# Expert weights split in chunks between the tiles, and the end of an attention stage reordered

**Trace summary.** One profiled execution on the slowest core, in us unless ns is written; L12 is line 12 of the kernel. 1 busy time (PEld: TensorE's weight loads), 2 busy tenths in 40 slices (PEclk: granted clock), 3 DMA queues, 4 the chain that ended last, 5 costly groups with the idle time before them and its releaser, 6 DMA issues. The chain is left out here.

```text
span 2287.1 us, 35105 instructions
## 1 busy us (share of the span) xinstructions
PE 1919.1 (84%) x12804; PEld 1329.9 (58%) x12804; DVE 1235.8 (54%) x1858; ACT 894.4 (39%) x1536; POOL 1285.2 (56%) x822
## 2 busy tenths in 40 slices
PE   5777549999999999999999937888882899796698
PEld 4666524454444545454545425666662889796698
DVE  5666436655666565666665425665751453542343
ACT  4554324434334342434344304333220555453355
POOL 2333228878878686878788614355350453634633
PEclk9888869999999999999999969889996899998799
DMA  2212221223232222313232240122223233233132
GB/s 100 74 55 73 100 90 38 75 56 84 56 93 56 75 65 65 75 31 97 50 89 51 56 139 27 51 59 67 63 70 120 37 77 87 68 80 114 22 50 43
DMA packets 81461, 158.68 MB, mean 69 GB/s; under 512 B 14352, under 2 KB 63504, under 8 KB 75536
## 3 DMA queue, kind: packets, MB, share of 16 engines
q1 hardware_dynamic: 66752, 138.70, 21.8%
q0 software_dynamic: 14592, 18.40, 4.8%
HBM read 80.91 MB, written 44.17 MB: 55 GB/s over the span
## 5 line engine op out<-in xcount | busy, mean ns | idle before, releaser
L914 ACT ACTIVATE a_pr<-a_pT 128x1024 f32<-128x1024 f32 x256 | 262.1, 1024 | 427.1 <-PE a_pT L737 427.1
L947 POOL TENSOR_TENSOR a_total<-a_total,a_pr 128x1024 f32<-128x1024 f32 x128 | 322.0, 2516 | 148.9 <-ACT a_pr L914 148.6
L819 DVE TENSOR_REDUCE a_row_max<-a_pG 128x2 f32<-128x1024 f32 x256 | 309.1, 1220 | 150.1 <-PE a_pG L711 150.0
L1817 DVE TENSOR_TENSOR c_h_lo<-c_h,c_h_hi 128x256 fp32r<-128x256 f32 x288 | 155.1, 548 | 257.6 <-ACT c_h_hi L1792 257.3
L750 PE MATMUL a_pA<-a_pr,a_v 128*64 128x512 f32 x1024 | 277.1, 619 | 0.1
L1792 ACT ACTIVATE c_h<-c_pU,c_b_c 128x256 f32<-128x256 f32 x288 | 138.4, 481 | 254.8 <-PE c_pU L101 254.8
L99 PE MATMUL c_pU<-c_xT_hi,c_w_lo 128*128 128x256 f32 x576 | 168.6, 293 | 40.2 <-remote 40.2
L99 PE MATMUL c_pY<-c_w_hi,c_h_lo 128*128 128x256 f32 x576 | 164.8, 286 | 30.1 <-DVE c_h_lo L1817 30.1
L928 POOL TENSOR_TENSOR a_by_cos<-a_by_cos,a_swapped 128x1024 f32<-128x1024 f32 x64 | 157.1, 2455 | 46.9 <-DMA a_swapped<-a_by_sin 46.8
L947 POOL TENSOR_TENSOR a_total<-a_pr 128x1024 f32<-128x1024 f32 x64 | 151.8, 2371 | 55.7 <-ACT a_pr L914 55.4
L100 PE MATMUL c_pU<-c_xT_lo,c_w_hi 128*128 128x256 f32 x576 | 164.4, 285 | 0.0
(11 more groups left out here) (243 smaller groups left out, 4532.7 us busy)
## 6 DMA issues: line engine op xcount, KB each, us to landing
a_swapped<-a_by_sin SPq DMA_DIRECT2D x256, 128.0 KB, 2.3
a_inv_by_head<-mid_inverses SPq DMA_DIRECT2D x32, 512.0 KB, 5.8
c_x_t<-mid_rows SPq DMA_DIRECT2D x37, 272.0 KB, 2.8
d_raw<-in_weights SPq DMA_DIRECT2D x4, 2180.0 KB, 9.0
c_raw<-in_weights SPq DMA_DIRECT2D x4, 2180.0 KB, 8.8
mid_latents<-f_c_parts SPq DMA_DIRECT2D x8, 1024.0 KB, 3.9
a_latent_parts<-mid_latents SPq DMA_DIRECT2D x8, 1024.0 KB, 7.1
f_x_t<-in_x SPq DMA_DIRECT2D x8, 512.0 KB, 3.8
```

Of the source, the lines that this page charges most:

```text
L819: nc.vector.reduce_max(row_max[:, u % 2, :, t], pair[:], AX.X).then_inc(read, 1)
L914: nc.scalar.activation(pr[:, n % RP, :, :], pT[:], ACT.Exp, scale=SCALE).then_inc(exp_done, 1)
L947: nc.gpsimd.tensor_tensor(total[:, u % 2, :, :], before, pr[:, n % RP, :, :], ALU.add).then_inc(summed, 1)
L1817: nc.vector.tensor_tensor(h_lo[:, m % RH, :], h[:, m % RH, :], h_hi[:, m % RH, :], ALU.subtract).then_inc(h_lo_done[m % RH], 1)
```

**Starting point.**

| what | value |
|---|---|
| median of the timed runs | 2278.98 us |
| profiled execution, and its span | 2288.77 us, 2287.1 us |
| TensorE busy (whole span) | 84% |
| GpSimd busy; VectorE; ScalarE | 56%; 54%; 39% |
| stage c, from its first issue (SyncE) to the end | 1760.00 to 2287.1 us |
| last y written by VectorE (start of the instruction) | 2279.59 us |
| scatters of y in stage c (two a tile) | 72, so 36 tiles |
| GpSimd, from one id load to the next with a backlog | 10.40 us (1898.12 to 1908.52) |
| weights of one expert, issue to landing | 2180 KB, 9.0 us |
| an x tile, issue to landing (median) | 272 KB, 2.8 us |

**Task.**

```python
x = x + L0_attn(xn) + L0_ffn(xn)
xn = layernorm(x)
# L1 attention: q = elu(x Wq) + 1, k = elu(x Wk) + 1, causal sums of k v, divided by q . sum of k, then Wo
gate = softmax(xt @ Wg + bg); idx = top_k(gate, 2); sel = 1 where chosen
for e in range(8):
    h = relu(xt @ W1[e] + b1[e])
    y = h @ W2[e] + b2[e]
    out = out + sel[:, e:e+1] * y
x = x + L1_attn(xn) + out
```

**Patch.** The weights lose their b1 and b2 columns, which are loaded for all experts at once (b1 on SyncE's queue, b2 on ScalarE's, between the weights of experts 1 and 2). The rest, 4096 columns, is cut in four chunks of 1024. Rings of three hold raw, high and low weights. Expert 0 is split in stage b, by ScalarE and GpSimd, after their last work there; its tiles share memory with two tiles of stage b (`scores`, `own`) that are no longer in use only then or were never at the same place. Expert 1 is split at the start of GpSimd's program in stage c, and expert e + 2 in chunks, one in each tile of expert e: the cast between the id load and the send, the subtraction between the send and the wait for it; a second loop does the chunks that the tiles left. In stage b the rank round moves from step 1 to step 2, `count_tiles` from step 2 to 3, `find_slots` behind the last state addition, and the pad stores behind the last batch's denominators.

```diff
@@ stage b: order of rounds, SyncE, TensorE
         for b in range(B + 1):
             for t in range(NT):
+                if b < B and t == 2:
+                    number("rank", b)
                 if b + 1 < B:
                     number_slot(b + 1, t)
-                if b < B and t == 1:
-                    number("rank", b)
...
                     if b >= 1:
                         invert(b - 1)
+                        if b == B:
+                            end_experts()
                         store(b - 1)
-                    if b == B - 1:
-                        sp.wait_ge(counted, 4)
-                        sp.dma_start(out[T:T + TILE, :].rearrange("(t p) d -> p t d", p=P), pad[:, :, 0:D]).then_inc(padded, 16)
-                        for e in range(NE):
-                            count = sp.value_load(counts[0:1, e:e + 1], min_val=0, max_val=T)
-                            sp.dma_start(rows[bass.ds(count + e * CAP, TILE), :].rearrange("(t p) d -> p t d", p=P),
-                                         pad[:]).then_inc(padded, 16)
...
+                        if b < B and t == 2:
+                            rank(b)
                         if b + 1 < B:
                             make(b + 1, t)
-                        if b < B and t == 1:
-                            rank(b)
@@ stage b: end of ScalarE's and GpSimd's programs
+                act.wait_ge(o_done, NT * B)
+                act.wait_ge(dispatched, 16)
+                for i in range(CHUNKS):
+                    part_ = slice(i * CHUNK, (i + 1) * CHUNK)
+                    nc.scalar.copy(dispatch.w_hi[:, part_], dispatch.raw[:, part_]).then_inc(first_hi, 1)
...
+                    add_state(b, 2)
                     find_slots(b)
-                    add_state(b, 2)
                     send(b)
+                for i in range(CHUNKS):
+                    part_ = slice(i * CHUNK, (i + 1) * CHUNK)
+                    pool.wait_ge(first_hi, i + 1)
+                    nc.gpsimd.tensor_tensor(dispatch.w_lo[:, part_], dispatch.raw[:, part_], dispatch.w_hi[:, part_],
+                                            ALU.subtract).then_inc(first_lo, 1)
@@ stage c: ScalarE and VectorE
-                nc.scalar.copy(w1_hi[0][:], raw1[0]).then_inc(first_hi, 1)
                 x_high()
-                for dst, src in ((w2_hi[0], raw2[0]), (b1_c[0], raw_b1[0]), (b2_row[0], raw_b2[0])):
-                    nc.scalar.copy(dst[:], src).then_inc(first_hi, 1)
+                load_weights(nc.scalar, 1)
+                act.dma_start(b2_row[:], b2).then_inc(b2_in, 16)
+                load_weights(nc.scalar, 2)
+                act.wait_ge(b1_in, 16)
...
-                dve.wait_ge(first_hi, 1)
-                nc.vector.tensor_tensor(w1_lo[0][:], raw1[0], w1_hi[0][:], ALU.subtract).then_inc(first_lo, 1)
                 x_low()
-                dve.wait_ge(first_hi, 4)
-                nc.vector.tensor_tensor(w2_lo[0][:], raw2[0], w2_hi[0][:], ALU.subtract).then_inc(first_lo, 1)
                 dve.sem_inc(y_free, 1)
+                dve.wait_ge(b2_in, 16)
@@ stage c: GpSimd (settle() is the end of the old send: it waits for the scatters and frees y)
                 for e in range(NE):
-                    if e + 1 < NE:
-                        split(e + 1)
+                    ahead = e + 2 < NE
+                    if e == 0:
+                        pool.wait_ge(raw_in[1], 16)
+                        for c in range(CHUNKS):
+                            split_high(1, c * CHUNK)
+                            split_low(1, c * CHUNK)
+                        pool.sem_inc(splits, 1)
+                    if ahead:
+                        pool.wait_ge(raw_in[(e + 2) % RW], 16 * (1 + (e + 2) // RW - ((e + 2) % RW == 0)))
                     with pool.Fori(0, tiles_of(pool, e)) as i:
-                        send(row_of(e, i))
+                        load_ids(row_of(e, i))
+                        if ahead:
+                            split_high(e + 2, (i % CHUNKS) * CHUNK)
+                        send()
+                        if ahead:
+                            split_low(e + 2, (i % CHUNKS) * CHUNK)
+                        settle()
+                    if ahead:
+                        with pool.Fori(pool.value_load(rest[0:1, e:e + 1], min_val=1, max_val=CHUNKS - 1), CHUNKS) as i:
+                            split_high(e + 2, i * CHUNK)
+                            split_low(e + 2, i * CHUNK)
+                        pool.sem_inc(splits, 1)
```

More of the change, by code:

```diff
@@ L50 @@
 DW = D + 16
-WIDE = 2 * KC * FF + MC + D
+WIDE = 2 * KC * FF
+CHUNKS = 4
+CHUNK = WIDE // CHUNKS
 EPS = 1e-5
@@ L985, in stage_b @@
         sb, sem = st.sb, st.lasting
-        ident = sb("ident", [P, P])
+        ident = dispatch.ident
         own2 = sb("own2", [P, 2])
@@ L1008, in stage_b @@
         kT = sb("kT", [P, 2, NC1, S])
-        q_own = sb("q_own", [P, 2, NC1, 2, S])
+        q_own = dispatch.own
         k_nat = sb("k_nat", [P, 2, NT - 1, D])
         v = sb("v", [P, 2, NT, H1, CL])
-        a = sb("a", [P, 2, 4, NC1, 2, P])
+        a = dispatch.scores
         state = sb("state", [P, NT - 1, NC1, 8, CL])
@@ L1039, in stage_b @@
         counts = sb("counts", [P, NE], mybir.dt.int32)
-        trips = dispatch.trips
+        trips, rest = dispatch.trips, dispatch.rest
         pG = [st.bank(f"pG{i}") for i in range(2)]
@@ L1080, in stage_b @@
         padded = sem("padded")
+        dispatched = sem("dispatched")
+        first_hi = sem("first_hi")
+        first_lo = sem("first_lo")
         stored = [sem(f"stored{i}") for i in range(RX)]
@@ L1145, in invert, with end_experts @@
                                      invs[b % 2, j:j + 1, :].to_broadcast([16, 4 * S])).then_inc(inv_in, 16)
+                def end_experts():
+                    sp.wait_ge(counted, 5)
+                    sp.dma_start(out[T:T + TILE, :].rearrange("(t p) d -> p t d", p=P), pad[:, :, 0:D]).then_inc(padded, 16)
+                    for e in range(NE):
+                        count = sp.value_load(counts[0:1, e:e + 1], min_val=0, max_val=T)
+                        sp.dma_start(rows[bass.ds(count + e * CAP, TILE), :].rearrange("(t p) d -> p t d", p=P),
+                                     pad[:]).then_inc(padded, 16)
                 def store(b):
@@ L1158, in _ @@
                 load(1)
-                sp.dma_start(dispatch.raw[:], weights[0:P, :]).then_inc(padded, 16)
+                sp.dma_start(dispatch.raw[:], weights[0:P, :]).then_inc(dispatched, 16)
                 for b in range(B + 1):
@@ L1164, in _ @@
                         invert(b - 1)
+                        if b == B:
+                            end_experts()
                         store(b - 1)
-                    if b == B - 1:
-                        sp.wait_ge(counted, 4)
-                        sp.dma_start(out[T:T + TILE, :].rearrange("(t p) d -> p t d", p=P), pad[:, :, 0:D]).then_inc(padded, 16)
-                        for e in range(NE):
-                            count = sp.value_load(counts[0:1, e:e + 1], min_val=0, max_val=T)
-                            sp.dma_start(rows[bass.ds(count + e * CAP, TILE), :].rearrange("(t p) d -> p t d", p=P),
-                                         pad[:]).then_inc(padded, 16)
-                sp.wait_ge(padded, 16 * (NE + 2))
+                sp.wait_ge(dispatched, 16)
+                sp.wait_ge(padded, 16 * (NE + 1))
                 for i in range(RX):
@@ L1432, in count_tiles @@
                     nc.vector.tensor_scalar(trips[:], n_trips[:], 1.0, None, ALU.add).then_inc(counted, 1)
+                    nc.vector.tensor_scalar(rest[:], n_trips[:], 1.0, float(CHUNKS - 1), ALU.add, ALU.min).then_inc(counted, 1)
                 def make(b, t):
@@ L1463, in _ @@
                             make(b + 1, t)
-                        if b == B - 1 and t == 2:
+                        if b == B - 1 and t == 3:
                             count_tiles()
@@ L1550, in _ @@
                     for t in range(NT):
+                        if t == 2:
+                            take_ranks(b)
                         if b + 1 < B:
                             make(b + 1, t)
-                        if t == 1:
-                            take_ranks(b)
                         take_out(b, t)
@@ L1630, in _, with stage_c @@
                         own_queries(b + 1)
+                    add_state(b, 2)
                     find_slots(b)
-                    add_state(b, 2)
                     send(b)
+                for i in range(CHUNKS):
[3 more added lines that the diff above has]
+                                            ALU.subtract).then_inc(first_lo, 1)
+                pool.wait_ge(first_lo, CHUNKS)
                 for i in range(2):
                     pool.wait_ge(sent[i], 32 * NT * (B // 2))
-def stage_c(nc, weights, ident_d, rows, out, dispatch):
+def stage_c(nc, weights, b1, b2, rows, out, dispatch):
     with ExitStack() as ctx:
@@ L1644, in stage_c @@
```

(80 more changed lines are left out.)

**Forecast.** The prediction took the kernel to be bound by a chain of transfers ending the second attention, then by experts' tiles that TensorE does not run back to back. 10.6 + 4 + 71 + 5 = 91 us saved gives 2188 us, range 2165 to 2222.

**Outcome.** Faster: a run takes 2.0% less time than it did.

| | before | with the change |
|---|---|---|
| median of the timed runs | 2284.89 us (8 runs) | 2237.63 us (8 runs, 2234.84 to 2243.19) |
| ratio to before | | 0.9799, interval 0.9783 to 0.9816 |
| profiled execution, span | 2288.77 us, 2287.1 us | 2236.73 us, 2235.1 us |
| stage c: first issue, first y, last y | 1760.00, 1794.08, 2279.14 us | 1737.50, 1769.11, 2227.00 us |

The kernel became 2.0% faster, 47 us; 91 us were forecast. (The kernel before has five more runs here than at the prediction; its median over all eight is 5.9 us above that of the first three.)

The account below looks back on a forecast made before the run.

Parts of the forecast that it names:

- the steady state of the experts' tiles: Experts' stage: 36 tiles at 11.6 us are 418 us, 499 us pass; of 81 us difference, 71 us counted as saved.
- 10 us of stalls: Experts' stage: part of the 81 us left unsaved, for the start, the one-tile expert and x tiles queued behind weights.
- Both fit into waits that the send has anyway: GpSimd, per chunk: cast 0.95 us fits the ids wait 2.2 us, subtraction 2.3 us the scatter wait 3.7 us.
- the way to a slower kernel: Experts 0 to 5: chunks hold VectorE off and lengthen GpSimd's send, 16 us a tile, costing 110 us, 2298 us; slower 0.03.
- The period itself: Experts' tiles: 11.6 us for each of 36 tiles, 418 us in all.
- The start of the experts' stage: First expert: the split goes under the attention's tail, but VectorE waits for b2 rows until about 19 us; saves 4 us.
- The rank round: Second attention: TensorE's 2.0 us wait per batch goes, but sends bound the next norm about equally closely; 5 us in all.
- The pads: End of the attention: eight pad stores, issued for 8.41 us, delay the last batch's denominators; putting them behind saves 10.6 us.

**Why the prediction was right or wrong.**

The main cause of the measured outcome is that GpSimd no longer splits a whole expert between two sends: with the four chunks put back together ahead of each expert's tiles the kernel took 2261.61 us instead of 2237.63, so 24.0 of the 47 us are the interleaving (23 by the ratios to the kernel before). Second comes the rank round one step later: put back, the kernel took 2249.87 us, so it brings 12.2 us (8 by the ratios). The pads behind the last denominators bring 2 to 7 us (2240.26 us with them back; 7 us in the trace of the stretch that they act on). If the parts add up, some 4 to 13 us are left for the earlier split of the first expert and the rest, which weren't run alone. The rings of three by themselves bring the tiles nothing: with the chunks put back together, rings and all, 486.9 us pass from the first y to the last, and 485.1 before (some 8 us of a longer period of each tile counted in).

The direction was right. The size was wrong, 91 us forecast and 47 measured, and the term that failed is the steady state of the experts' tiles: 71 us forecast, 27 measured (485.1 us from the first to the last y before, 457.9 after).

- "I leave 10 us of stalls (the start, the expert of one tile, x tiles queued behind weights)." This step failed first. There are 52 us over 11.6 us a tile, and 25 of them lie in four periods. The forecast assumed that an expert has tiles enough to carry its four chunks. Experts 4 and 5 have one tile each; the three chunks that each leaves are done in one go, 13 us on GpSimd between two sends, which is the old split again. With the loop of left-over chunks taken out, the kernel took 2208.67 us, 29.0 us less, and 21.5 us of that came from the four periods around these two experts (71.25 to 49.74 us). Some 4 us of these are TensorE's clock, by estimate from the products' distances: behind the waits its granted clock was 0.50 in one stretch and 0.59 in another, and 1.00 over the four periods in the kernel without that loop. The tile counts stood in the trace of before, where GpSimd's sends between two splits can be counted, and its two longest periods, 30.2 and 28.3 us, were those of the short experts: 44 of the 79 us that were to be gained lay in the four periods there, the place with the fewest tiles to hide anything in. With the 13.0 us of held subtractions (next point), 3.7 us for the left-over chunks of the longer experts and about 7 us for a longer period outside the four, some 48 of the 52 us are accounted for.
- "Both fit into waits that the send has anyway." On GpSimd this held: it has 2.00 us left over in a tile with chunks. On VectorE it didn't: h_lo, VectorE's subtraction for the low part of h, takes 0.43 us alone, is held while GpSimd subtracts for 2.98 us, and the period of a tile goes from 11.82 to 12.1 us and more. With the chunks in the tiles left out, the kernel took 2226.43 us, 11.2 us less. The prediction had this mechanism, as the way to a slower kernel, at 4.4 us a tile; it was 0.6 us (13.0 us over the 22 periods from tile 1 to 23). Its sum for that way was also a little high: 4.4 us in the 24 tiles of experts 0 to 5 are 106 us, not 110. The Trainium skill, in "SBUF — State Buffer", section "SBUF: two separate sides", says that a GpSimd instruction that reads SBUF and a VectorE instruction with two SBUF inputs take a shared pair of ports as an exclusive lock, the later one blocking fully. By that rule an h_lo that comes while GpSimd subtracts waits for the end of the subtraction; the trace agrees, three h_lo beside one subtraction took 4.13 us, against 0.43 us for one alone.
- The period itself was taken as 11.6 us, and every kernel with the new layout has 11.82 us where no chunk runs: some 8 us over 35 periods. Why isn't known.
- The start of the experts' stage: 4 us forecast, 2.5 measured, for the reason that the forecast gave, the wait for the b2 rows. The first product came early, at 6.7 us, and VectorE then stood until the b2 rows, queued behind 2 MB of weights, had come; the first h_lo started 18.3 us into the stage, where "about 19 us" was said.
- The rank round: 5 us forecast, 12.2 measured. The step that failed is that the sends bound the next norm about equally closely, and so would keep what TensorE gains. TensorE's seven waits of 2.0 us are gone and the batches became 2.3 us shorter (243.4 us over six, 257.3 before, 257.1 with the rank round put back); the sends did not hold them.
- The pads: 10.6 us forecast, 2 to 7 measured. By the traces the last denominators leave 24.9 us after the reciprocal of the denominators before them instead of 35.3, 10.4 us less, as forecast. But from there to the start of the experts' stage it takes 29.1 us instead of 26.2: the denominators come back 3.5 us after their issue instead of 2.3, VectorE's first instruction on them takes 1.00 us instead of 0.20, and the last 32 products 9.7 us instead of 8.9. The instruction is held by the split of the first expert: it ends at 1714.79, and GpSimd's last subtraction at 1714.74; in all five kernels with the pads behind it ends 0.05 us after that subtraction, and with the pads back, where it runs after the split, it takes 0.20 us. The products start after the split, at 1723.90, and are slower by the clock: the granted clock was 0.73 over them, against 0.80 before and 0.81 with the pads back. Why the denominators take longer to come back isn't shown.

**What to carry to other kernels.**

Work that is spread over the iterations of a loop is hidden only as far as there are iterations: read the smallest trip count from the trace and price what it leaves over, since the left-over runs in one go at the very place from which it was to be taken. A slot in one engine's wait isn't a free slot: look at what another engine does in the same microseconds, here VectorE's short subtractions beside GpSimd's long one. And price a wait of 2 us that comes in every batch of a chain at its full length, until a trace shows another engine at its heels.

**What the runs showed of the hardware that had not been expected.**

Where no chunk runs, a tile took 11.60 us before and 11.82 us in the changed kernel and in its five edits, by the starts of VectorE's y, with the same instructions in the same order. Before, some parts of a tile have products that start 0.113 to 0.114 us apart in the mean of six, others 0.117 to 0.119; after, it is 0.117 to 0.121 throughout. The windows of about one clean tile each, before and then after (busy us of TensorE, weight loads, VectorE, ScalarE, GpSimd, then granted clock, DMA share, GB/s):

```profile
2209.40:2221.00 11.60, 11.60 (x103) 11.60 (x102) 4.93 (x13) 6.93 (x18) 4.11 (x4) 1.00 0.30 43
```

```profile
2150.00:2161.80 11.80, 11.80 (x102) 11.80 (x101) 4.94 (x13) 6.92 (x18) 4.12 (x4) 1.00 0.28 46
```

The granted clock is 1.00 in both, the upper of the two levels, 2.4 GHz, so it isn't the clock. The engines beside TensorE do the same in both, so they don't stretch it either. The weights lie elsewhere in memory, and in one tile instead of two; whether either of these does it stays open.
